# Adaptive layer norm, attention and a gated expert layer on 8 cores: out-projection weights loaded and scaled earlier and on another engine, GpSimd's subtractions moved

## The chip, the cores and the metric

The kernel runs as one launch on the 8 cores of one Trainium2 chip, four cores to a die. Each core has TensorE (PE), VectorE (DVE), ScalarE (ACT), GpSimd (POOL) and SyncE (SP), which here issues the transfers. The time of a run is that of its slowest core, in microseconds (us). The kernel before takes 577.34 us, the median of 3 runs (576.62 to 578.23). The cores don't exchange data: each works on its own half of one batch element, so the slowest core alone sets the time.

## What is computed

One transformer layer with modulation, in float32, for 4 batch elements of 1024 tokens, width 1024 and 16 heads:

```python
mod = (_silu(c) @ wmod).reshape(4, 6, 1, -1)           # sa, ca, ga, sb, cb, gb
ga = (2 * (ga >= 0) - 1) * jnp.maximum(jnp.abs(ga), 0.25)
gb = (2 * (gb >= 0) - 1) * jnp.maximum(jnp.abs(gb), 0.25)
h = _layernorm(x) * (1 + ca) + sa
x = x + ga * attn(h, Wq, Wk, Wv, Wo, bo)               # causal, softmax, 16 heads of 64
h = _layernorm(x) * (1 + cb) + sb
x = x + gb * ffn(h, W, b, lora_A, lora_B, gate_w, gate_b)
# ffn: h @ W.T + b, plus for each token the two best of 8 experts of rank 16,
# weighted by a softmax over their two gate logits
```

## The kernel before

**Precision.** A float32 product is made of three matmuls on operands that are split in two: a high part (a copy in the type fp32r) and a low part (the value minus its high part). So each weight matrix and each activation needs a copy, mostly on ScalarE, and a subtraction, on VectorE or GpSimd. `Wo_hi`, `Wo_lo` are such a pair, and so are `c_hi`, `c_lo` (the attention's output), `Ww_hi`, `Ww_lo` (weights of the last layer with the experts' A and the gates beside them), `LB_hi`, `LB_lo` (the experts' B) and `h_hi`, `h_lo` (called `h2` in the code).

**Stages.** A core computes 4 of the 8 tiles of 128 tokens of one batch element. `attention_phase` loops over 8 pairs of heads (`n`, 0 to 7). Each pair has 11 slots (`j`), written out by hand: in slot j TensorE computes the scores of unit j, transposes the probabilities of unit j-2 and multiplies them by V, and between these it projects Q, K and V of the next pair. VectorE does in slot j: the row maxima (`negmax`), a sum of two context parts (`ctxT`), the scaling of the probabilities by the inverse row sum (`Pb<-Pb,rinv`), the low part of their transposes (`PT_lo`), a step of the modulation sum (`mod_acc`, in slots 0, 2, 4 and 6) and the low part of Q and K. In the last pair (n = 7) there is nothing left to project for a next pair; there TensorE works on the out-projection: `first_part(i)` in slots 3 to 7 sums the products of pairs 0 to 6 with `Wo_hi` for half i of tiles 0 and 1 in `psX`, and VectorE adds each sum to `xt` (`add_part`, "xt<-xt,psX"). TensorE's next `first_part` waits for that addition. `rest_start` (slots 8 to 10) and `rest_end` follow.

**The way to the first part.** The out-projection weights are scaled by the gate `ga` before they are split: load (`load_wo`, four transfers of two of the 8 row blocks each), `Wo_in<-Wo_in,ga` (8 operations of GpSimd), `Wo_hi` (ScalarE, in slots 2 to 4 of the last pair by `WO_PLAN`), `Wo_lo` (GpSimd). `first_part(0)` needs `Wo_hi` of block k for its step k, and `c_lo` of tile 0, which GpSimd computes behind all eight scalings.

**The second stage.** `feed_forward_phase` starts on all engines together. TensorE ends the out-projection of tiles 2 and 3 (`output_projection`), with the transposes of tile 0's normalised rows between (`psH<-identf,xn`). VectorE works in this order: `projection(0)` (adds the out-projection to x and takes statistics), `statistics(0)` (mean and variance, with an inverse root by three Newton steps on 128x1 operands, L208 and L212), `normalize(0)`, two `weight_lo` ("Ww_lo<-Ww_in,Ww_hi"), the same for tile 1, a third `weight_lo`, `norm_lo(0)` ("h_lo<-h2n,h_hi"), `projection(2)`, `projection(3)`. GpSimd adds the bias to tiles 2 and 3 of x and computes five of the eight `Ww_lo`. `feed_forward(0)`, the rest of the program for TensorE, needs all of `Ww_lo` and `LB_lo`, `h_lo` of tile 0 and `projection(2)`, which frees its bank.

**What sets the order.** Each engine runs its instructions in the order in which they are written; semaphores join the engines. There is one transfer queue, SyncE's, and its waits stand in line with its transfers.

## Time and profile before

| | |
|---|---|
| median of 3 runs | 577.34 us (576.62 to 578.23) |
| profiled execution, its own time | 579.07 us |
| its span (slowest core, first to last instruction) | 577.3 us |
| spans of the 8 cores | 568.7 to 577.3 us |
| busy share of the span, slowest core | PE 87%, DVE 71%, ACT 47%, POOL 27% |
| mean granted clock of TensorE, by core | 0.951 to 0.963 of full speed |

The rows below come from this one execution. Times in rows are counted from the core's first instruction. "x4" is a count of merged instructions, the number behind the time is then their sum, and a bracket tells how long the engine stood idle before the row and for whom. The shares of busy time are means over stages of different kinds, so the rows are read stage by stage.

### The profile page before, as it was taken

What the parts mean: (1) busy time and instruction counts of PE and PEld (TensorE: products, weight loads), DVE (VectorE), ACT (ScalarE), POOL (GpSimd) and SP (SyncE); (2) the same over time, 40 slices, a digit from 0 to 9 for tenths busy, and PEclk for the clock granted to TensorE, in tenths of its full rate; (3) what the DMA queues carried; (4) which work ended last, traced back from release to release, by engine and by line L of the source; (5) the groups of instructions that cost most, each with busy time, mean ns of one, the idle gap of its engine ahead of it and who ended that gap; (6) DMA issues with size and microseconds to landing.
All of it is one profiled execution on the core that took longest, in us unless ns stands there. A gap on an engine that the chain in (4) does not pass through costs nothing. (4 is left out here: it accounts for less than half of the span.)

```text
span 577.3 us, 7399 instructions; the slowest of 8 cores (568.7 to 577.3 us)
## 1 busy us (share of the span) xinstructions
PE 502.9 (87%) x2680; PEld 423.0 (73%) x2680; DVE 411.5 (71%) x706; ACT 272.7 (47%) x507; POOL 155.7 (27%) x78
## 2 busy tenths in 40 slices
PE   0577789999999999999999999999829995779995
PEld 0465667878887878887877888887617784679995
DVE  4999457857865975974886884768559739966654
ACT  1557645745655554754654573544635333212220
POOL 1035631111110301301111111107299709301120
PEclk9979897999999999999999999999959998779999
DMA  7995054401602422332252180222960024000001
GB/s 202 328 340 185 1 146 135 154 29 49 202 18 74 141 79 74 96 124 74 73 147 70 14 281 6 71 97 70 285 258 2 1 89 185 1 0 37 2 37 72
DMA packets 16291, 61.33 MB, mean 106 GB/s; under 512 B 2304, under 2 KB 2688, under 8 KB 15232
## 3 DMA queue, kind: packets, MB, share of 16 engines
q1 hardware_dynamic: 16256, 60.87, 32.6%
q8 instruction: 21, 0.34, 0.2%
q14 instruction: 14, 0.11, 0.1%
HBM read 54.57 MB, written 2.10 MB: 98 GB/s over the span
## 5 line engine op out<-in xcount | busy, mean ns | idle before, releaser
L498 POOL TENSOR_TENSOR W_lo<-W_in,W_hi 128x1024 fp32r<-128x1024 f32 x21 | 50.1, 2387 | 253.5 <-ACT W_hi L901 253.5
L606 PE MATMUL psX<-hT_hi,W_hi 128*128 128x512 f32 x280 | 114.9, 410 | 0.0
L606 PE MATMUL psX<-hT_lo,W_hi 128*128 128x512 f32 x280 | 110.5, 395 | 0.0
L606 PE MATMUL psX<-hT_hi,W_lo 128*128 128x512 f32 x280 | 110.4, 394 | 0.0
L827 ACT ACTIVATE PT_hi<-psT 128x512 fp32r<-128x512 f32 (+1 forms) x96 | 47.1, 526 | 65.3 <-PE psT L571 65.0
L1016 DVE TENSOR_SCALAR Pb<-Pb,rinv 128x256 f32<-128x256 f32 (+1 forms) x64 | 61.7, 964 | 0.3
L606 PEld LDWEIGHTS psX<-hT_hi,W_lo 128*128 128x128 f32 x280 | 53.0, 189 | 11.4
L606 PEld LDWEIGHTS psX<-hT_lo,W_hi 128*128 128x128 f32 x280 | 53.3, 190 | 9.1
L606 PEld LDWEIGHTS psX<-hT_hi,W_hi 128*128 128x128 f32 x280 | 53.2, 190 | 8.9
L1024 DVE TENSOR_TENSOR PT_lo<-psT,PT_hi 128x512 fp32r<-128x512 f32 (+1 forms) x96 | 54.2, 591 | 3.4 <-ACT PT_hi L827 3.3
L571 PE MATMUL psT<-identf,Pb 128*128 128x128 f32 x320 | 47.5, 278 | 6.1 <-DVE PT_lo L1024 3.5
L590 PE MATMUL psPV<-PT_hi,Vs 128*128 128x256 f32 x192 | 47.4, 284 | 1.7 <-DVE PT_lo L1024 1.7
L1006 DVE TENSOR_REDUCE negmax<-psA 128x1 f32<-128x256 f32 (+1 forms) x32 | 22.1, 690 | 36.6 <-PE psA L556 36.1
L851 ACT ACTIVATE Zs<-psX 128x512 f32<-128x512 f32 x34 | 20.4, 599 | 56.9 <-PE psX L606 56.9
L1006 DVE TENSOR_REDUCE negmax<-psB 128x1 f32<-128x512 f32 (+1 forms) x32 | 30.4, 950 | 22.9 <-PE psB L556 22.9
L571 PEld LDWEIGHTS psT<-identf,Pb 128*128 128x128 f32 x320 | 36.5, 142 | 12.8 <-DVE Pb L1016 8.6
L591 PE MATMUL psPV<-PT_lo,Vs 128*128 128x256 f32 x192 | 44.8, 281 | 0.0
L590 PEld LDWEIGHTS psPV<-PT_hi,Vs 128*128 128x128 f32 x192 | 36.8, 192 | 3.6 <-DVE PT_lo L1024 3.1
L1068 DVE SCALAR_TENSOR_TENSOR mod_acc<-late_w,c_silu,mod_acc 128x1024 f32<-128x1024 f32 x28 | 39.1, 1396 | 0.1
L591 PEld LDWEIGHTS psPV<-PT_lo,Vs 128*128 128x128 f32 x192 | 36.9, 192 | 0.1
L815 ACT ACTIVATE Pb<-psB,negmax 128x512 f32<-128x512 f32 (+1 forms) x32 | 28.9, 904 | 15.0 <-DVE negmax L1006 15.0
L1480 ACT ACTIVATE h2n<-psH,mod_cols 128x128 f32<-128x128 f32 x32 | 12.0, 456 | 48.6 <-PE psH L1391 48.6
(268 smaller groups left out, 1089.0 us busy)
## 6 DMA issues: line engine op xcount, KB each, us to landing
late_w<-in_wlate SPq DMA_DIRECT2D x32, 512.0 KB, 5.1
W_in<-in_wqkv SPq DMA_DIRECT2D x23, 512.0 KB, 5.0
early_w<-in_wearly SPq DMA_DIRECT2D x16, 512.0 KB, 18.1
Ww_in<-in_w SPq DMA_DIRECT2D x4, 1160.0 KB, 11.0
xn<-in_x SPq DMA_DIRECT2D x8, 512.0 KB, 13.9
Qx<-Qs SPq DMA_DIRECT2D x16, 256.0 KB, 3.7
Wo_in<-in_wo SPq DMA_DIRECT2D x4, 1024.0 KB, 9.0
xt<-in_x SPq DMA_DIRECT2D x4, 512.0 KB, 7.3
```

Source lines behind the costliest of these rows:

```text
L498: pool.tensor_tensor(out=W[1][:, part, :, :], in0=W_in[:, n % 2, :, :], in1=W[0][:, part, :, :].bitcast(F32), op=ALU.subtract).then_inc(w_ ...
L571: last = pe.transpose(psT[i % 2][:, t * P:(t + 1) * P], Pb[:, u % 2, (k0 + t) * P:(k0 + t + 1) * P], identf[:, :])
L590: pe.matmul(psPV[:, q], v, hi[:, k, q], start=k == 0, stop=False)
L591: last = pe.matmul(psPV[:, q], v, lo[:, k, q], start=False, stop=k == tiles - 1)
L606: last = pe.matmul(out, weight, moving, start=i == 0, stop=i == ZMM - 1)
L815: act.activation(Pb[:, u % 2, 0:width], psS[u % 2][:, 0:width], ACT.Exp, bias=negmax[:, u:u + 1], accum_out=rowsum[:, u:u + 1]).then_inc(e ...
L827: act.activation(hi[:, k0:k0 + nk, q:q + P], psT[i % 2][:, 0:nk * P].rearrange("p (k q) -> p k q", q=P), ACT.Copy).then_inc(pthi_done, 1)
L851: act.activation(z_copy(pair, unit)[:, :], psZ[:, :] if pair else first_bank[unit], ACT.Copy).then_inc(zs_done, 1)
L1006: dve.tensor_reduce(negmax[:, u:u + 1], psS[u % 2][:, 0:key_tiles(u) * P], AX.X, ALU.max, negate=True).then_inc(max_done, 1)
L1016: dve.tensor_scalar(Pb[:, u % 2, 0:width], Pb[:, u % 2, 0:width], rinv[:, u:u + 1], None, ALU.mult).then_inc(norm_done, 1)
L1024: dve.tensor_tensor(lo[:, k0:k0 + nk, q:q + P], psT[i % 2][:, 0:nk * P].rearrange("p (k q) -> p k q", q=P), hi[:, k0:k0 + nk, q:q + P].bit ...
L1068: ins = dve.scalar_tensor_tensor(out=acc[:, :], in0=late_w[:, i % 2, :], scalar=c_silu[:, k:k + 1], in1=acc[:, :], op0=ALU.mult, op1=ALU.add)
```

## The change

Four things move.

1. All four loads of `Wo_in` are issued in pair 6 ahead of the last swap of Q's halves; before, two of them came behind it.
2. The eight scalings by `ga` go from GpSimd to VectorE, two each at the end of slots 7 to 10 of pair 6 (`SCALE_SLOTS`). `c_lo` of tiles 0 and 1 goes from GpSimd to slots 2 and 4 of VectorE's last pair (`SPLIT_SLOTS`), and the bias additions to x from slots 2 and 3 to slots 3 and 5 (`BIAS_SLOTS`).
3. In the second stage GpSimd's `Ww_lo` of blocks 1, 3 and 5 waits until tile 0 is normalised and that of block 7 until tile 1 is (`xn_done`). VectorE takes block 6 and both bias additions, and TensorE waits for `LB_lo` only ahead of the experts' matmuls.
4. The remaining loads of `Ww_in` are issued ahead of those of x.

```diff
+SCALE_SLOTS = {7: (0, 1), 8: (2, 3), 9: (4, 5), 10: (6, 7)}
+SPLIT_SLOTS, BIAS_SLOTS = (2, 4), (3, 5)
...
                     sp.wait_ge(z_done, z_count(n + 1, V0 + 1))
-                    load_wo(0)
-                    load_wo(2)
+                    for k in range(0, KT, 2):
+                        load_wo(k)
                 swap_q(n + 1)
...
-            load_wo(4)
-            load_wo(6)
...
-            pool.wait_ge(gates_ready, 1)
-            for k in range(KT):
-                pool.wait_ge(wo_in[k // 2], 16)
-                pool.tensor_tensor(out=Wo_in[:, k, :], in0=Wo_in[:, k, :], in1=ga[:, :], op=ALU.mult
-                                   ).then_inc(wo_scaled, 1)
-            for t in range(2):
-                split_context_lo(pool, t, clo_done)
...
+            def scale_wo(k):
+                dve.wait_ge(wo_in[k // 2], 16)
+                dve.tensor_tensor(Wo_in[:, k, :], Wo_in[:, k, :], ga[:, :], ALU.mult).then_inc(wo_scaled, 1)
...
+                    if n == PAIRS - 2:
+                        for k in SCALE_SLOTS.get(j, ()):
+                            scale_wo(k)
                     if n == PAIRS - 1:
-                        if j in (2, 3):
-                            add_bias(j - 2)
+                        if j in BIAS_SLOTS:
+                            add_bias(BIAS_SLOTS.index(j))
+                        if j in SPLIT_SLOTS:
+                            split_context_lo(dve, SPLIT_SLOTS.index(j), clo_done)
                         for i, pairs in OUT_PLAN.get(j, ()):
                             if DONE[-1] in pairs:
                                 add_part(i)
...
+            for i in range(WW_AHEAD, KT // 2):
+                load_w(i)
             load_x(2)
             load_x(3)
...
-            add_bias(2)
-            add_bias(3)
-            for k in range(KT):
-                if k not in ON_DVE:
-                    weight_lo(pool, k)
+            for k in (1, 3, 5):
+                if k == 1:
+
+                    pool.wait_ge(xn_done, 1)
+                weight_lo(pool, k)
+
+            pool.wait_ge(xn_done, 2)
+            weight_lo(pool, 7)
...
-                pe.wait_ge(ww_ready, KT + 1)
+                pe.wait_ge(ww_ready, KT)
...
+                pe.wait_ge(lb_ready, 1)
                 experts(0)
```

**GpSimd, from the last pairs into the second stage.** Before, its instructions from the weights of Q, K and V on are these:

```order
L498 TENSOR_TENSOR W_lo<-W_in,W_hi 128x1024 x21
L512 TENSOR_TENSOR Wo_in<-Wo_in,ga 128x1024 x8
L353 TENSOR_TENSOR c_lo<-ctxT,c_hi 128x896 x2
L518 TENSOR_TENSOR Wo_lo<-Wo_in,Wo_hi 128x1024 x8
L353 TENSOR_TENSOR c_lo<-ctxT,c_hi 128x896 x2
L221 UNCONDITIONAL_BRANCH
L1347 UNCONDITIONAL_BRANCH
L1357 IOTA iota_i 128x8
L1355 TENSOR_TENSOR xt_62<-xt_62,bo_b 128x1024
L1355 TENSOR_TENSOR xt_63<-xt_63,bo_b 128x1024
L1315 TENSOR_TENSOR Ww_lo<-Ww_in,Ww_hi 128x1160 x5
L1364 TENSOR_TENSOR LB_lo<-LB_in,LB_hi 128x1024
```

Now GpSimd has this between the same two ends:

```order
L499 TENSOR_TENSOR W_lo<-W_in,W_hi 128x1024 x21
L512 TENSOR_TENSOR Wo_lo<-Wo_in,Wo_hi 128x1024 x8
L356 TENSOR_TENSOR c_lo<-ctxT,c_hi 128x896 x2
L223 UNCONDITIONAL_BRANCH
L1349 UNCONDITIONAL_BRANCH
L1355 IOTA iota_i 128x8
L1317 TENSOR_TENSOR Ww_lo<-Ww_in,Ww_hi 128x1160 x4
L1365 TENSOR_TENSOR LB_lo<-LB_in,LB_hi 128x1024
```

Thirteen long operations are gone from it: eight scalings, two `c_lo`, two bias additions and one `Ww_lo`.

**VectorE, last pair, slots 4 and 5.** These are the rows around the first two additions of TensorE's parts; before:

```order
L1016 TENSOR_SCALAR Pb<-Pb,rinv 128x1024
L1024 TENSOR_TENSOR PT_lo_89<-psT,PT_hi_88 128x4x128
L1024 TENSOR_TENSOR PT_lo_89<-psT,PT_hi_88 128x2x128
L1068 SCALAR_TENSOR_TENSOR mod_acc<-late_w,c_silu,mod_acc 128x1024
L1194 TENSOR_TENSOR xt_60<-xt_60,psX 128x512
L1011 RECIPROCAL rinv<-rowsum 128x1
L1006 TENSOR_REDUCE negmax<-psB 128x1
L1031 TENSOR_TENSOR ctxT<-psPV,ctx_lo 64x2x128
L1016 TENSOR_SCALAR Pb<-Pb,rinv 128x256
L1024 TENSOR_TENSOR PT_lo_89<-psT,PT_hi_88 128x4x128 x2
L1194 TENSOR_TENSOR xt_60<-xt_60,psX 128x512
```

The same part of the program with the change, from slot 4's `PT_lo` on:

```order
L1018 TENSOR_TENSOR PT_lo_89<-psT,PT_hi_88 128x4x128
L1018 TENSOR_TENSOR PT_lo_89<-psT,PT_hi_88 128x2x128
L1062 SCALAR_TENSOR_TENSOR mod_acc<-late_w,c_silu,mod_acc 128x1024
L356 TENSOR_TENSOR c_lo<-ctxT,c_hi 128x896
L1192 TENSOR_TENSOR xt_60<-xt_60,psX 128x512
L1005 RECIPROCAL rinv<-rowsum 128x1
L1000 TENSOR_REDUCE negmax<-psB 128x1
L1025 TENSOR_TENSOR ctxT<-psPV,ctx_lo 64x2x128
L1010 TENSOR_SCALAR Pb<-Pb,rinv 128x256
L1018 TENSOR_TENSOR PT_lo_89<-psT,PT_hi_88 128x4x128 x2
L1184 TENSOR_TENSOR xt_61<-xt_61,bo_b 128x1024
L1192 TENSOR_TENSOR xt_60<-xt_60,psX 128x512
```

`c_lo` of tile 1 now stands ahead of the first part's addition, and tile 1's bias ahead of the second's.

**VectorE, second stage.** Before, from the normalisation of tile 0 to the statistics of tile 1:

```order
L1559 TENSOR_SCALAR xn<-xt_60,mean,rstd 128x1024
L1638 CAST iota<-iota_i 128x8
L1315 TENSOR_TENSOR Ww_lo<-Ww_in,Ww_hi 128x1160 x2
L1542 TENSOR_TENSOR xt_61<-xt_61,psB 128x512 x2
L1546 BN_STATS st<-xt_61 128x6 x2
```

Now:

```order
L1565 TENSOR_SCALAR xn<-xt_60,mean,rstd 128x1024
L1644 CAST iota<-iota_i 128x8
L1317 TENSOR_TENSOR Ww_lo<-Ww_in,Ww_hi 128x1160 x2
L1554 TENSOR_TENSOR xt_62<-xt_62,bo_b 128x1024
L1554 TENSOR_TENSOR xt_63<-xt_63,bo_b 128x1024
L1317 TENSOR_TENSOR Ww_lo<-Ww_in,Ww_hi 128x1160
L1544 TENSOR_TENSOR xt_61<-xt_61,psB 128x512 x2
L1548 BN_STATS st<-xt_61 128x6 x2
```

Both bias additions and one more `Ww_lo` now stand ahead of tile 1's projection; a `Ww_lo` behind tile 1's normalisation, with `h_lo` next, is there in both.

## Rows read from the trace of the kernel before

**Rows 1.** Spans and granted clocks of the cores, two of eight.

```profile
core 0: 574.7 us, clock 0.954
...
core 3: 577.3 us, clock 0.951
```

**Rows 2.** The page's slices, 40 equal ones of the span, TensorE's busy tenths.

```profile
PE   0577789999999999999999999999829995779995
```

**Rows 3.** Who waited for whom, microseconds 380 to 515: total, times, longest.

```profile
PE psH L1391 <- DVE xn L1559: 8.7, 1, 8.7
```

**Rows 4.** Timeline of TensorE, last pair and start of the feed-forward: start, us.

```profile
429.50 0.77 PE L712 MATMUL psX<-Wo_hi,c_hi 128*128 128x512 f32 x1 [13.12 <-POOL c_lo L353]
...
508.59 0.66 PE L1408 MATMUL psG<-Ww_hi,h_hi 128*128 128x384 f32 x1 [3.93 <-DVE xt L1542]
```

**Rows 5.** Timeline of GpSimd, last pair.

```profile
414.88 11.51 POOL L512 TENSOR_TENSOR Wo_in<-Wo_in,ga 128x1024 f32<-128x1024 f32 x4 [13.93 <-DMA Wo_in<-in_wo]
...
431.42 22.07 POOL L518 TENSOR_TENSOR Wo_lo<-Wo_in,Wo_hi 128x1024 fp32r<-128x1024 f32 x8
```

**Rows 6.** Busy time by stretch: us, PE, PEld, DVE, ACT, POOL, clock, DMA share, GB/s.

```profile
391.00:408.60 17.60, 16.40 (x94) 13.81 (x93) 13.90 (x16) 8.00 (x15) 9.95 (x4) 1.00 0.33 88
...
432.90:453.40 20.50, 19.99 (x115) 16.43 (x114) 18.53 (x25) 10.00 (x20) 20.50 (x8) 1.00 0.01 2
```

**Rows 7.** Timeline of GpSimd, one scaling in pair 6.

```profile
392.26 3.08 POOL L512 TENSOR_TENSOR Wo_in<-Wo_in,ga 128x1024 f32<-128x1024 f32 x1
```

**Rows 8.** Timeline of VectorE, pair 6, slots 7 and 8.

```profile
392.48 0.60 DVE L1016 TENSOR_SCALAR Pb<-Pb,rinv 128x768 f32<-128x768 f32 x1
...
393.78 2.11 DVE L1016 TENSOR_SCALAR Pb<-Pb,rinv 128x1024 f32<-128x1024 f32 x1
...
396.85 4.65 DVE L1042 SCALAR_TENSOR_TENSOR Qs<-Zs,Qs 64x512 fp32r<-64x512 f32 x2
```

**Rows 9.** Timeline of ScalarE, last pair.

```profile
411.08 0.69 ACT L815 ACTIVATE Pb<-psB,negmax 128x512 f32<-128x512 f32 x1 [1.42 <-DVE negmax L1006]
...
424.36 2.95 ACT L989 ACTIVATE Wo_hi<-Wo_in 128x1024 fp32r<-128x1024 f32 x3
```

**Rows 10.** Timeline of VectorE, last pair.

```profile
409.10 1.29 DVE L1068 SCALAR_TENSOR_TENSOR mod_acc<-late_w,c_silu,mod_acc 128x1024 f32<-128x1024 f32 x1
...
435.18 2.48 DVE L1068 SCALAR_TENSOR_TENSOR mod_acc<-late_w,c_silu,mod_acc 128x1024 f32<-128x1024 f32 x1
437.58 0.68 DVE L1194 TENSOR_TENSOR xt<-xt,psX 128x512 f32<-128x512 f32 x1
```

**Rows 11.** Timeline of VectorE, second stage.

```profile
471.00 0.69 DVE L1542 TENSOR_TENSOR xt<-xt,psX 128x512 f32<-128x512 f32 x1 [4.45 <-PEq L221]
...
475.31 2.26 DVE L208 SCALAR_TENSOR_TENSOR rtmp<-rstd,hvar 128x1 f32<-128x1 f32 x1
...
490.44 3.08 DVE L1559 TENSOR_SCALAR xn<-xt,mean,rstd 128x1024 f32<-128x1024 f32 x1
...
498.37 1.28 DVE L1542 TENSOR_TENSOR xt<-xt,psB 128x512 f32<-128x512 f32 x2
...
504.03 0.81 DVE L1559 TENSOR_SCALAR xn<-xt,mean,rstd 128x1024 f32<-128x1024 f32 x1
504.76 1.36 DVE L1315 TENSOR_TENSOR Ww_lo<-Ww_in,Ww_hi 128x1160 fp32r<-128x1160 f32 x1
506.03 1.22 DVE L1631 TENSOR_TENSOR h_lo<-h2n,h_hi 128x1024 fp32r<-128x1024 f32 x1
```

**Rows 12.** Timeline of GpSimd, second stage.

```profile
479.86 13.12 POOL L1315 TENSOR_TENSOR Ww_lo<-Ww_in,Ww_hi 128x1160 fp32r<-128x1160 f32 x5
```

**Rows 13.** Core 0, timelines of VectorE and TensorE, second stage.

```profile
470.16 0.69 DVE L1542 TENSOR_TENSOR xt<-xt,psX 128x512 f32<-128x512 f32 x1 [4.46 <-PEq L221]
...
488.29 7.57 DVE L1315 TENSOR_TENSOR Ww_lo<-Ww_in,Ww_hi 128x1160 fp32r<-128x1160 f32 x2
...
505.98 0.66 PE L1408 MATMUL psG<-Ww_hi,h_hi 128*128 128x384 f32 x1 [10.57 <-DVE xt L1542]
```

More of the change, by code:

```diff
@@ L329, in attention_phase @@
         wo_in, wo_hi, wo_lo = [sem(f"wo_in{k}") for k in range(KT // 2)], sem("wo_hi"), sem("wo_lo")
+        clo_late = sem("clo_late")
         chi_done, clo_done, clo_last = sem("chi_ahead"), sem("clo_ahead"), sem("clo_last")
@@ L520, in _ @@
             for t in range(2, OWN):
-                split_context_lo(pool, t, clo_done)
+                split_context_lo(pool, t, clo_late)
             pool.wait_ge(wo_lo, KT)
-            pool.wait_ge(clo_done, OWN)
+            pool.wait_ge(clo_late, OWN - 2)
         @block.tensor
@@ L1293, in feed_forward_phase @@
         A0 = E - FC[2][0]
-        ON_DVE = (0, 2, 4)
         LAST_COLUMNS = (FC[0], (FC[2][0], E), FC[1])
         rows_in, last_chain, x_biased = sem("rows_in"), sem("last_chain"), sem("x_biased2")
-        ww_hi, ww_ready = sem("ww_hi"), sem("ww_ready")
+        ww_hi, ww_ready, lb_ready = sem("ww_hi"), sem("ww_ready"), sem("lb_ready")
         iota_done, iota_ready = sem("iota_done"), sem("iota_ready")
@@ L1330, in load_w @@
                 sp.dma_start(Ww_in[:, 2 * i:2 * i + 2, :], w[:, 2 * i:2 * i + 2, :]).then_inc(ww_in[i], 16)
+            for i in range(WW_AHEAD, KT // 2):
+                load_w(i)
             load_x(2)
             load_x(3)
+            sp.dma_start(gate_bb[:, :], gate_b.broadcast_to([P, NE])).then_inc(rows_in, 16)
             sp.dma_start(bw_b[:, :], bw.broadcast_to([P, E])).then_inc(rows_in, 16)
-            sp.dma_start(gate_bb[:, :], gate_b.broadcast_to([P, NE])).then_inc(rows_in, 16)
-            for i in range(WW_AHEAD, KT // 2):
-                load_w(i)
             for t in range(OWN - 1):
@@ L1351, in residual @@
                 pool.tensor_tensor(out=xt[t][:, :], in0=xt[t][:, :], in1=yb[:, :], op=ALU.add).then_inc(y_done, 1)
-            def add_bias(t):
-                pool.wait_ge(x_in[t], 16)
-                pool.tensor_tensor(out=xt[t][:, :], in0=xt[t][:, :], in1=bo_b[:, :], op=ALU.add).then_inc(x_biased, 1)
             pool.iota(iota_i[:, :], pattern=[[1, NE]], base=0, channel_multiplier=0).then_inc(iota_done, 1)
-            add_bias(2)
-            add_bias(3)
-            for k in range(KT):
-                if k not in ON_DVE:
-                    weight_lo(pool, k)
+            for k in (1, 3, 5):
[4 more added lines that the diff above has]
+            weight_lo(pool, 7)
             pool.wait_ge(ww_hi, KT + 1)
             pool.tensor_tensor(out=LB_lo[:, :], in0=LB_in[:, :], in1=LB_hi[:, :].bitcast(F32), op=ALU.subtract
-                               ).then_inc(ww_ready, 1)
+                               ).then_inc(lb_ready, 1)
             for t in range(OWN - 1):
@@ L1548, in projection, with add_bias @@
                 last.then_inc(bn_done, 1)
+            def add_bias(t):
+                dve.wait_ge(x_in[t], 16)
+                dve.tensor_tensor(xt[t][:, :], xt[t][:, :], bo_b[:, :], ALU.add).then_inc(x_biased, 1)
             def statistics(t):
@@ L1639, in _ @@
             dve.wait_ge(iota_ready, 1)
-            weight_lo(dve, ON_DVE[0])
-            weight_lo(dve, ON_DVE[1])
+            weight_lo(dve, 0)
+            weight_lo(dve, 2)
+            add_bias(2)
+            add_bias(3)
+            weight_lo(dve, 4)
             projection(1)
@@ L1644, in _ @@
             normalize(1)
-            for k in ON_DVE[2:]:
-                weight_lo(dve, k)
+            weight_lo(dve, 6)
             norm_lo(0)
```

## The prediction

> **What bounds the kernel now.** I read five views, from coarse to fine. The list of cores first: core 3 is slowest at 577.3 us, core 0 takes 574.7 [rows 1]; both count, since the slower of them after the change sets the time. Then the page's slices: TensorE is at nine tenths nearly throughout, with one hole in slice 32 (about 417 to 430 us) and a second, shallow one from 476 to 505 [rows 2]. So a gain must come out of these two. Third, the waits and TensorE's timeline: in the first hole it stands 13.12 us until 429.50, for GpSimd's `c_lo` [rows 4]; in the second it waits 8.7 us for the first normalised rows [rows 3] and 3.93 us ahead of the feed-forward at 508.59 [rows 4]. Fourth, GpSimd in the first hole: it scales four blocks of `Wo_in` from 414.88 on, for which it had waited 13.93 us on the transfer; `c_lo` stands behind them, and only at 431.42 does `Wo_lo` start, 22.07 us for eight, 2.76 each [rows 5].
>
> Last, VectorE beside GpSimd. From `projection(0)` at 471.00 to tile 0's normalisation at 490.44 it needs 19.44 us; the same instructions for tile 1 take from 498.37 to 504.03, 5.66 us [rows 11]. A Newton step on 128x1 values takes 2.26 us in the first [rows 11], while GpSimd runs operations of 13.12/5 = 2.62 us [rows 12]. So such a VectorE operation waits until GpSimd's current one ends, and then GpSimd's next waits for it. A step of the modulation sum takes 1.29 us with GpSimd silent and 2.48 beside it, yet an addition out of PSUM 0.68 beside it [rows 10]: what waits has two inputs in SBUF, or scales SBUF to SBUF (normalisation: 3.08 against 0.81 [rows 11]). I call these locked operations. The Trainium skill (SBUF — State Buffer, Who interferes with whom) says the same of the pair of ports that the two engines share; by that rule, which the rows bear out, the change's scalings, `c_lo` and bias additions on VectorE are all of the locked kind.
>
> **The first hole, step by step.** *Pair 6.* Eight scalings join VectorE's slots 7 to 10. No row shows one there; the nearest below is `h_lo`, same size, alone, 1.22 us [rows 11], the nearest above 7.57/2 = 3.8 us, somewhat larger and beside GpSimd [rows 13]. GpSimd has nothing to do there any more, since its next instruction, `Wo_lo`, waits for a `Wo_hi` of the last pair; that excludes the upper end, and I take 1.22: 8 x 1.22 = 9.8 us. From 391.0 to 408.6 VectorE idles 17.60 - 13.90 = 3.7 us [rows 6], and gets back what it lost beside GpSimd: 2.11 - 0.81 = 1.3 for a scaling of `Pb`, and as much for each of the two operations on Q [rows 8, 11], 3.9 in all. It enters the last pair 9.8 - 3.7 - 3.9 = 2.2 us late; TensorE, which waits for its results with some room, about 1 us late. That room is the cover; without it the full 2.2 is lost. SP's queue passes four transfers ahead of Q's swap instead of two. The swap waits for the operations on Q, which end about 401.5 (396.85 + 4.65 [rows 8]), so the queue has long been through with the weights, and this costs nothing.
>
> *Slots 1 to 4 of the last pair.* `c_lo` of tile 0 needs no GpSimd now, and `first_part(0)` is held by ScalarE. It does exp, `Wo_hi` and `c_hi` without a pause from 411.08 and began `Wo_hi` of block 2 at 424.36 [rows 9], after a wait for VectorE of some 3 us that a bias addition had caused. That wait goes, the 2.2 us come on top: block 2 is ready at about 424.5. TensorE works on it then, where before it only began block 0 at 429.50 [rows 4] and block 2 two microseconds later: 7 us ahead, and as much at the end of the part.
>
> *Where most of that goes.* GpSimd's `Wo_lo` now starts when `Wo_hi` of block 0 is there, near 419 instead of 431, so its stream lies beside VectorE's slots 3 to 7. In slots 4 to 7 before, VectorE was busy 18.53 of 20.50 us [rows 6], so there is no room. Slot 4 has three locked operations instead of two, `c_lo` of tile 1 being new; each now meets a GpSimd operation of about 2.25 us. From 425.4: 3 x 2.25 of waiting + 0.8 + 1.2 + 1.1 of work = 435.3. Then comes the addition that frees `psX`; it stood at 437.58 [rows 10]. So the 7 us have become 2.3. Late next is `first_part(1)`. TensorE idles some 4 us before it, and behind such a pause its first matmul is slow (0.66 us after 3.93 us of idling [rows 4]); slot 5 adds a bias addition of 1.2 ahead of the next `psX` addition. From slot 6 on VectorE meets the end of the stream earlier than before and regains some. I take 2.0 us. Bounds: 0.4, if the slow matmuls and the bias addition add up, and 7.0, if the locked operations of slot 4 meet gaps of GpSimd.
>
> **The second hole.** Time 0 is the start of the stage, 471.00. Statistics and normalisation of tile 0 now run with GpSimd silent: the like block took 5.66 and the normalisation 0.75, and tile 0's is done at 6.4. Then the two engines share the lock in turns until VectorE's list up to tile 1 is through: GpSimd's three `Ww_lo` at 2.5 (2.62 less the overlap) and VectorE's three at 1.3 and two bias additions at 1.15 [rows 11, 12]: 6.6 + 7.5 + 3.9 + 2.3 = 20.3. Core 0 shows the turns: two such `Ww_lo` beside GpSimd take 7.57, that is 2 x (2.5 + 1.3) [rows 13]. Tile 1's block with GpSimd silent: + 5.66 = 26.0, normalised at 26.7. Then `Ww_lo` of block 6 (1.3), a turn of GpSimd (block 7, 2.5), `h_lo` (1.15), `projection(2)` (1.3): 33.0. TensorE is through with the out-projection near 23 and waits. Before, it started at 508.59 - 471.00 = 37.6 on core 3 [rows 4, 11] and at 505.98 - 470.16 = 35.8 on core 0 [rows 13]. The saving is 4.6 and 2.8 us; it was 13.8 in the statistics alone, and the difference is what three operations taken over from GpSimd cost VectorE, and the turns. `LB_lo` comes later, behind a wait now placed ahead of the experts, some 15 us into the feed-forward, and is covered. The transfers of x, now behind the weights, are needed only at 14, so they are covered too.
>
> **Sum.** Core 3: 577.3 - 2.0 - 4.6 = 570.7. Core 0: 574.7 - 2.0 - 2.8 = 569.9. Core 3 stays slowest, and the profiled execution of 579.07 would become 572.5. The median is 1.7 below that execution, which gives 570.8; if the slowest core of a usual run saves like core 0, it gives 577.34 - 4.8 = 572.5. I predict 571.3 us.
>
> **Rivals.** (a) *The first hole really closes*: the full 7.0 stays. For it: phases decide how long a locked operation waits, and before, slot 4 lost only some 1.2 us. Against: the stream has moved onto the slots with more locked work. 577.34 - 7.0 - 4.6 = 565.7. (b) *The first hole only moves*: nothing of it is kept, TensorE waits for `psX` as long as it waited for `c_lo`. For it: VectorE's 18.53 of 20.50. 577.34 less 4.6 or 2.8 = 572.7 to 574.5. (c) *GpSimd gets ahead of VectorE behind tile 1's normalisation*: then `LB_lo` too goes ahead of `h_lo`, a further 2.6 us, the start is at 35.6 and the second hole gives 2.0 or 0.2: 573.3 to 575.1. Against it, GpSimd's operation at 392.26 took 3.08 us and VectorE's scaling 0.2 us later its plain 0.60 [rows 7, 8], so VectorE, which goes from one operation to the next at once, gets the lock. The Trainium skill, in the same section, has the one that is issued first block the other; by that rule GpSimd would have won at 392.26, so this case's rows disagree with it there, and I go by the rows. (d) *The other side, slower*: the third of the four loads lands after VectorE has reached its scaling in slot 9, at about 404. The scaling then holds the last sum and K's low part, behind which the last pair's scores wait. Each microsecond by which it lands after 404 is one more on 571.3; from 410 on the change is slower than before, and a landing at 414 gives 581. Against it: issued at about 384, the loads have 20 us until then, and GpSimd was already at a scaling at 392.26 [rows 7]. (e) The pieces cancel: no change.
>
> **Chances.** The forecast, 569 to 573.5: 0.50. (a) 0.16. (b) 0.16. (c) 0.08. (d) 0.05. (e) 0.05. One measurement of this kernel can tell 0.3%, 1.7 us, from no change: faster 0.87, within 0.07, slower 0.06. The range leaves out (d), (e) and the outer ends of (a) and (c): 565.8 to 575.3; the likeliest case alone has 569 to 573.5.
>
> **What would show it.** VectorE's scalings of `Wo_in` near 1.2 us each. TensorE at block 2 near 424 to 425, then a new wait of some 4 us for "xt<-xt,psX" in slot 5, and the first `psX` addition near 435. If that wait is missing, (a) holds. In the second stage Newton steps of 0.2 us, the first normalisation 6.4 us after the start, the feed-forward at 33.0; at 35.6 it is (c). Most likely to be wrong is how GpSimd's stream and VectorE's slots 3 to 7 interleave, since each locked operation waits between nothing and 2.3 us.

## The result, and the profile after

The changed kernel takes 568.79 us, the median of 4 runs (567.95 to 571.11), beside 577.24 for the kernel before (4 runs, 576.62 to 578.23): a ratio of 0.9858, 95% interval 0.9826 to 0.9891. The forecast was 571.3, so the gain of 8.5 us is 2.5 more than forecast. The profiled execution took 569.05 us. Comparisons below use executions in which all cores were granted a like clock; on one chip many were not, and where a count of runs is given below it is of those.

The list of cores after the change, slowest and fastest of eight:

```profile
core 1: 566.2 us, clock 0.962
...
core 6: 562.2 us, clock 0.968
```

The page's 40 slices of the slowest core: TensorE's busy tenths and, below, its granted clock.

```profile
PE   0577889999999999999999999999868999489995
...
PEclk9979897999999999999999999999977999979999
```

The deep hole of [rows 2], the slice at 2, is now a 6 between two 8s (the slices beside it were 8 and 9 before); the shallow one (5, 7, 7) has become one slice at 4. To size both I cut each core's execution at the same instructions. "Mark" is VectorE's row maximum of slot 7 of pair 6, the last one ahead of anything that the change touches. Medians of 8 cores, with the range where it is over 0.3 us:

| us | before | after |
|---|---|---|
| mark to the last pair's first row maximum | 17.3 (16.7 to 20.4) | 19.3 |
| to the first `psX` addition | 28.2 (26.9 to 29.6) | 23.6 |
| to the fourth | 15.2 (15.1 to 16.3) | 16.6 (15.6 to 16.7) |
| to the second stage's start | 16.6 (15.5 to 18.2) | 15.6 |
| mark to the second stage's start | 77.2 (75.4 to 80.6) | 75.1 (74.1 to 75.2) |
| from there to tile 0 normalised | 21.8 (15.4 to 22.5) | 6.5 |
| from there to the feed-forward | 36.8 (35.8 to 37.6) | 32.9 |
| feed-forward to the end | 68.3 (67.4 to 68.9) | 67.9 (67.6 to 68.4) |

The row "mark to the second stage's start" is the one to look at. The median core gains 2.1 us, but the time is the slowest core's: core 3 took 80.0, and no core of the changed kernel takes more than 75.2. Core 3 before against core 1 after, first to last row: 80.0 - 75.1 = 4.9 in the first hole, 37.6 - 32.8 = 4.8 in the second, 0.3 behind it, and 391.0 - 389.9 = 1.1 ahead of the mark, where nothing was changed: 11.1, the difference of the two spans, 577.3 and 566.2.

**The first hole after.** VectorE, core 1, timeline (start, us, then a bracket with idle time and its releaser):

```profile
392.45 2.35 DVE L1174 TENSOR_TENSOR Wo_in<-Wo_in,ga 128x1024 f32<-128x1024 f32 x2
...
394.90 0.75 DVE L1010 TENSOR_SCALAR Pb<-Pb,rinv 128x1024 f32<-128x1024 f32 x1
...
396.61 1.40 DVE L1036 SCALAR_TENSOR_TENSOR Qs<-Zs,Qs 64x512 fp32r<-64x512 f32 x2
...
424.95 1.37 DVE L1010 TENSOR_SCALAR Pb<-Pb,rinv 128x1024 f32<-128x1024 f32 x1
426.24 1.01 DVE L1018 TENSOR_TENSOR PT_lo<-psT,PT_hi 128x512 fp32r<-128x512 f32 x2
427.17 2.47 DVE L1062 SCALAR_TENSOR_TENSOR mod_acc<-late_w,c_silu,mod_acc 128x1024 f32<-128x1024 f32 x1
429.57 3.25 DVE L356 TENSOR_TENSOR c_lo<-ctxT,c_hi 128x896 fp32r<-128x896 f32 x1
432.74 0.67 DVE L1192 TENSOR_TENSOR xt<-xt,psX 128x512 f32<-128x512 f32 x1
```

A scaling takes 1.18 us, and the operations on `Pb` and Q, 2.11 and 4.65 in [rows 8], take 0.75 and 1.40. In slot 4 three locked operations, `Pb`, `mod_acc` and `c_lo`, wait for GpSimd, whose stream starts at 417.07, 14.4 us earlier than in [rows 5] (13.2 us earlier when both are counted from the core's own mark):

```profile
417.07 5.13 POOL L512 TENSOR_TENSOR Wo_lo<-Wo_in,Wo_hi 128x1024 fp32r<-128x1024 f32 x2 [42.70 <-ACT Wo_hi L983]
422.71 18.08 POOL L512 TENSOR_TENSOR Wo_lo<-Wo_in,Wo_hi 128x1024 fp32r<-128x1024 f32 x6 [0.51 <-ACT Wo_hi L983]
```

TensorE on the same core: the 13.12 us of [rows 4] are now waits of 0.67, 3.47 and 2.31 us, the second for a `Wo_hi`, the third for the addition behind `c_lo`. The last row is the feed-forward's start.

```profile
417.43 0.47 PE L706 MATMUL psX<-Wo_hi,c_hi 128*128 128x512 f32 x1 [0.67 <-DVE c_lo L356]
...
422.69 0.79 PE L706 MATMUL psX<-Wo_hi,c_hi 128*128 128x512 f32 x1 [3.47 <-ACT Wo_hi L983]
...
433.47 0.50 PE L706 MATMUL psX<-Wo_hi,c_hi 128*128 128x512 f32 x1 [2.31 <-DVE xt L1192]
...
497.82 0.66 PE L1409 MATMUL psG<-Ww_hi,h_hi 128*128 128x384 f32 x1 [9.01 <-DVE xt L1544]
```

**The second hole after.** VectorE again, from a Newton step to `projection(2)`:

```profile
469.27 0.22 DVE L210 SCALAR_TENSOR_TENSOR rtmp<-rstd,hvar 128x1 f32<-128x1 f32 x1
...
470.62 0.81 DVE L1565 TENSOR_SCALAR xn<-xt,mean,rstd 128x1024 f32<-128x1024 f32 x1
...
471.55 7.66 DVE L1317 TENSOR_TENSOR Ww_lo<-Ww_in,Ww_hi 128x1160 fp32r<-128x1160 f32 x2
479.22 4.77 DVE L1554 TENSOR_TENSOR xt<-xt,bo_b 128x1024 f32<-128x1024 f32 x2
483.91 1.35 DVE L1317 TENSOR_TENSOR Ww_lo<-Ww_in,Ww_hi 128x1160 fp32r<-128x1160 f32 x1
...
490.83 0.81 DVE L1565 TENSOR_SCALAR xn<-xt,mean,rstd 128x1024 f32<-128x1024 f32 x1
491.55 1.36 DVE L1317 TENSOR_TENSOR Ww_lo<-Ww_in,Ww_hi 128x1160 fp32r<-128x1160 f32 x1
492.83 3.65 DVE L1637 TENSOR_TENSOR h_lo<-h2n,h_hi 128x1024 fp32r<-128x1024 f32 x1
```

and GpSimd beside it:

```profile
471.52 10.25 POOL L1317 TENSOR_TENSOR Ww_lo<-Ww_in,Ww_hi 128x1160 fp32r<-128x1160 f32 x3 [6.44 <-DVE xn L1565]
491.72 3.68 POOL L1317 TENSOR_TENSOR Ww_lo<-Ww_in,Ww_hi 128x1160 fp32r<-128x1160 f32 x1 [9.95 <-DVE xn L1565]
```

The turns can be read off: two `Ww_lo` in 7.66 = 2 x (2.5 + 1.3), a bias addition with the third turn, and behind tile 1 one turn of block 7 ahead of `h_lo`, which is why that takes 3.65.

### The profile page after: what moved, and what is told of

It is laid out like the page before. It is cut to its first block and busy times, and to the rows that moved or that the text cites. A ratio compares the mean times of both kernels' runs of the same rounds, so it can differ in the third digit from the quotient of the medians.

```text
span 566.2 us, 7404 instructions; the slowest of 8 cores (562.2 to 566.2 us)
## 1 busy us (share of the span) xinstructions
PE 501.2 (89%) x2680; PEld 421.7 (74%) x2680; DVE 411.0 (73%) x719; ACT 272.9 (48%) x507; POOL 126.7 (22%) x65
## 5 line engine op out<-in xcount | busy, mean ns | idle before, releaser
L1010 DVE TENSOR_SCALAR Pb<-Pb,rinv 128x256 f32<-128x256 f32 (+1 forms) x64 | 58.2, 909 | 0.3
L845 ACT ACTIVATE Zs<-psX 128x512 f32<-128x512 f32 x34 | 20.4, 599 | 56.9 <-PE psX L600 56.9
L1000 DVE TENSOR_REDUCE negmax<-psB 128x1 f32<-128x512 f32 (+1 forms) x32 | 30.4, 950 | 23.3 <-PE psB L550 23.2
L565 PEld LDWEIGHTS psT<-identf,Pb 128*128 128x128 f32 x320 | 37.1, 143 | 13.4 <-DVE Pb L1010 9.3
L585 PE MATMUL psPV<-PT_lo,Vs 128*128 128x256 f32 x192 | 45.2, 283 | 0.0
L584 PEld LDWEIGHTS psPV<-PT_hi,Vs 128*128 128x128 f32 x192 | 37.1, 193 | 3.6 <-DVE PT_lo L1018 3.3
L809 ACT ACTIVATE Pb<-psA,negmax 128x256 f32<-128x256 f32 (+1 forms) x32 | 22.1, 691 | 24.9 <-DVE negmax L1000 24.9
## 6 DMA issues: line engine op xcount, KB each, us to landing
early_w<-in_wearly SPq DMA_DIRECT2D x16, 512.0 KB, 18.7
```

What stands on the lines that cost most here:

```text
L565: last = pe.transpose(psT[i % 2][:, t * P:(t + 1) * P], Pb[:, u % 2, (k0 + t) * P:(k0 + t + 1) * P], identf[:, :])
L584: pe.matmul(psPV[:, q], v, hi[:, k, q], start=k == 0, stop=False)
L585: last = pe.matmul(psPV[:, q], v, lo[:, k, q], start=False, stop=k == tiles - 1)
L809: act.activation(Pb[:, u % 2, 0:width], psS[u % 2][:, 0:width], ACT.Exp, bias=negmax[:, u:u + 1], accum_out=rowsum[:, u:u + 1]).then_inc(e ...
L845: act.activation(z_copy(pair, unit)[:, :], psZ[:, :] if pair else first_bank[unit], ACT.Copy).then_inc(zs_done, 1)
L1000: dve.tensor_reduce(negmax[:, u:u + 1], psS[u % 2][:, 0:key_tiles(u) * P], AX.X, ALU.max, negate=True).then_inc(max_done, 1)
```

## The experiments

The theory: the change works by its parts as forecast, a first stage without the chain of scalings and a second one in which VectorE and GpSimd take turns; but the first stage is worth more than 2.0 us to the time, since it makes all cores alike. The rival: it is worth 2.0, and the surplus lies elsewhere.

### Each stage alone

The first stage of the change, with the whole of `feed_forward_phase` as before; its GpSimd part, against the changed kernel:

```diff
-            for k in (1, 3, 5):
-                if k == 1:
-
-                    pool.wait_ge(xn_done, 1)
-                weight_lo(pool, k)
-
-            pool.wait_ge(xn_done, 2)
-            weight_lo(pool, 7)
+            add_bias(2)
+            add_bias(3)
+            for k in range(KT):
+                if k not in ON_DVE:
+                    weight_lo(pool, k)
```

> The first stage of the changed kernel with the second stage of the kernel before. Theory (two holes that add up): the second stage starts where it does with the change, near 465 us, and the feed-forward again 35.8 to 37.6 us after that instead of 32.9, so the time is 568.8 + 2.9 to 4.7 = 571.7 to 573.5. Newton steps of tile 0 take over 2 us again. Rival (the second hole costs nothing, since TensorE has other work in it): 568 to 570.

No comparison of times came out of this run. Its stages did: 75.1 or 74.1 us from the mark to the second stage, as after the change, and 34.5 to 37.1 from there to the feed-forward. It was run again, with the changed kernel beside it:

> The first stage of the change with the second stage of before, once more, for its time, which the first try did not settle. From the stages: the slowest core starts the second stage 75.1 us after pair 6's slot 7 instead of 80.0, and the second stage costs 34.5 to 37 us up to the feed-forward as before. Theory 'the first stage is worth more than 2.0 us, since it makes all cores alike': 4 to 5 us less than before, 572 to 573.5. Rival 'it is worth the 2.0 us of the forecast': 575 to 576.

> The kernel after, unchanged, as a yardstick for the two beside it: 568 to 570, each core's stretch from pair 6's slot 7 to the second stage's start 74.1 or 75.1 us, the feed-forward 32.9 us behind that.

On this chip the kernel before took 578.44 (median of 8 runs, 577.48 to 580.07), the first stage alone 573.23 (5 runs, 570.31 to 573.85), ratio 0.9883 [0.9852, 0.9913], and the whole change 569.02 (5 runs, 568.77 to 570.59), 0.9833 [0.9813, 0.9852]. By the medians the first stage gives 5.2 us and the second a further 4.2. The ratio, which is not the quotient of these medians (0.991), puts the first stage higher, at 6.8 us with an interval of 5.0 to 8.6, and the whole change at 9.7. So the split is known only to within 2 us or so, but the rival is out: 2.0 us less would be 576.4 on this chip, and the interval ends at 573.4. Part of the first stage's gain shows in the second, whose code is as before: in the profile of this run of the first stage alone the feed-forward starts 35.3 us after it on the median core, where the kernel before has 36.8.

The second stage alone, with the first as before; GpSimd's part of the first, against the changed kernel:

```diff
+            pool.wait_ge(gates_ready, 1)
+            for k in range(KT):
+                pool.wait_ge(wo_in[k // 2], 16)
+                pool.tensor_tensor(out=Wo_in[:, k, :], in0=Wo_in[:, k, :], in1=ga[:, :], op=ALU.mult
+                                   ).then_inc(wo_scaled, 1)
+            for t in range(2):
+                split_context_lo(pool, t, clo_done)
```

> The first stage of the kernel before with the second stage of the changed one. Theory (two holes that add up): the wait for c_lo is there as before, 13 us, and the feed-forward starts 32.9 us after the stage instead of 35.8 to 37.6; 577.2 - 2.9 to 4.7 = 572.5 to 574.3. Rival (the first hole is what all depends on): 576 to 578.

Measured 572.00, 572.46 and 572.96; the kernel before took 577.12 on that chip (median of 5 runs, 575.24 to 578.85), so 4.7 us less. The feed-forward starts 32.9 us after the stage on every core, and the way to the stage spreads from 75.8 to 81.0 us.

### Where the spread between cores comes from

In the kernel before, the cores part where the second half of `Wo_in` lands. GpSimd's timeline in the kernel before, the first scaling of that half, first on core 1 and then on core 7; the mark lies at 388.9 and 390.0:

```profile
409.56 11.48 POOL L512 TENSOR_TENSOR Wo_in<-Wo_in,ga 128x1024 f32<-128x1024 f32 x4 [12.29 <-DMA Wo_in<-in_wo]
...
415.99 11.61 POOL L512 TENSOR_TENSOR Wo_in<-Wo_in,ga 128x1024 f32<-128x1024 f32 x4 [14.83 <-DMA Wo_in<-in_wo]
```

That is 20.7 us behind the mark on core 1 and 26.0 on core 7. The queue, whose transfers stand behind the last swap of Q, issued this load at:

```profile
401.36 1.02 SPq L438 DMA_DIRECT2D Wo_in<-in_wo  x2
...
404.54 1.92 SPq L438 DMA_DIRECT2D Wo_in<-in_wo  x2
```

12.5 and 14.5 us behind the mark. So 2.0 of the 5.3 us are there when the load is issued, behind the swap, and the other 3.3 come between issue and use. Cores 1, 2, 5 and 6 start this scaling at 20.7 to 21.4 and reach the second stage after 75.4 to 76.0 us; cores 0, 3, 4 and 7 start it at 23.9 to 26.0 and need 78.4 to 80.6. Moving the loads alone tests it:

```diff
                     sp.wait_ge(z_done, z_count(n + 1, V0 + 1))
-                    load_wo(0)
-                    load_wo(2)
+                    for k in range(0, KT, 2):
+                        load_wo(k)
...
-            load_wo(4)
-            load_wo(6)
```

> The kernel before with one edit: all four loads of Wo_in ahead of the last swap of Q; the scalings and c_lo stay on GpSimd. Theory (the hole was GpSimd's wait of 13.9 us for the third and fourth load): GpSimd goes through its eight scalings from 390 on at 2.8 us each, until about 413, and c_lo of tile 0 is there at about 415.5, before TensorE asks for it; VectorE has locked operations beside GpSimd in slots 9 and 10, and no c_lo of its own. The second stage starts 4 to 7 us earlier than before, and the time is 570 to 573.5. Rival (the move to VectorE is needed): GpSimd beside VectorE delays Q and K by as much as is gained, 575 to 578.

Measured 575.53 and 575.66, 1.5 us less than the median of the kernel before on that chip. Its own runs spread from 575.24 to 578.85, so the time shows no gain for certain, and the rival's 575 to 578 holds. The way from the mark to the second stage is 76.1 to 77.9 us: the spread has gone from 5.2 to 1.8, yet the median only from 77.2 to 77.0. The rows show why. GpSimd now scales all eight blocks in pair 6:

```profile
390.62 20.89 POOL L510 TENSOR_TENSOR Wo_in<-Wo_in,ga 128x1024 f32<-128x1024 f32 x8 [15.43 <-DMA Wo_in<-in_wo]
```

and VectorE waits for it there, on Q as before and now on K too:

```profile
397.20 4.65 DVE L1040 SCALAR_TENSOR_TENSOR Qs<-Zs,Qs 64x512 fp32r<-64x512 f32 x2
...
408.28 3.78 DVE L1043 TENSOR_TENSOR Ks<-Zs,Ks 64x512 fp32r<-64x512 f32 x2 [0.24 <-ACT Ks L860]
```

The first hole is shorter (24.3 us from the first row maximum to the first addition, instead of 28.2), and 4.2 us are paid for it in pair 6 (21.5 instead of 17.3). VectorE pays for the same scalings with 19.3: there the engine matters.

### What the scalings cost VectorE

```diff
-                dve.tensor_tensor(Wo_in[:, k, :], Wo_in[:, k, :], ga[:, :], ALU.mult).then_inc(wo_scaled, 1)
+                dve.tensor_tensor(Wo_in[:, k, 0:8], Wo_in[:, k, 0:8], ga[:, 0:8], ALU.mult).then_inc(wo_scaled, 1)
```

> The kernel after, with VectorE's eight scalings of Wo_in cut to 8 of 1024 columns each; the rest of Wo_in stays unscaled, so this kernel leaves out most of that product, and its time shows what the scalings cost in pair 6. In the profile after, the last pair's first row maximum comes 19.3 us behind that of pair 6's slot 7; in the kernel before it was 17.3 on the median core. Theory 'the 9.4 us of scalings delay the last pair by about 2 us and all of it is on the path': the 19.3 becomes 16.5 to 17.5, the stretch to the second stage's start 72 to 73.5 instead of 75.1, the time 2 to 3 us less than that of the kernel after. Rival 'the delay is taken up by ScalarE's chain of Wo_hi copies in slots 1 to 4': the row maximum is earlier, but the stretch stays at 74 to 75.1 and the time within 1 us.

Measured 565.99 (5 runs, 565.56 to 566.73), 3.0 us less than the whole change on the same chip. VectorE on core 2, whose mark is at 389.6:

```profile
392.19 0.23 DVE L1174 TENSOR_TENSOR Wo_in<-Wo_in,ga 128x8 f32<-128x8 f32 x2
...
405.77 0.42 DVE L1000 TENSOR_REDUCE negmax<-psA 128x1 f32<-128x256 f32 x1 [0.44 <-PE psA L550]
```

The row maximum comes at 16.2 instead of 19.3, and every later stretch is unchanged (23.6, 16.6, 15.6 us). All 3.1 us reach the second stage's start; ScalarE's `Wo_hi` takes up nothing. The edit takes 8.5 us out of VectorE (9.7 us of scalings become 1.3), and 3.1 come back: the rest, nearly two thirds, had fitted into its idle time.

### The order inside slots 4 and 5

```diff
+                        for i, pairs in OUT_PLAN.get(j, ()):
+                            if DONE[-1] in pairs:
+                                add_part(i)
                         if j in BIAS_SLOTS:
                             add_bias(BIAS_SLOTS.index(j))
                         if j in SPLIT_SLOTS:
                             split_context_lo(dve, SPLIT_SLOTS.index(j), clo_done)
-                        for i, pairs in OUT_PLAN.get(j, ()):
-                            if DONE[-1] in pairs:
-                                add_part(i)
```

> The kernel after, with one thing moved: in VectorE's slots 4 and 5 of the last pair the addition of TensorE's part ('xt<-xt,psX') stands ahead of c_lo of tile 1 and ahead of tile 1's bias addition, where the change put it behind them. In the profile after, TensorE waits 2.31 us for that addition behind c_lo, which takes 3.25 us beside GpSimd. Theory 'the wait for psX in slot 5 lies on the path': the first addition ends about 3.2 us earlier, the wait is gone, and the stretch from slot 7 of pair 6 to the start of the second stage goes from 75.1 to 72.5 to 74 us; in all 566.5 to 568 beside 568.8. Rival 'TensorE has other work in those slots and the time comes back as a wait for c_lo of tile 1 in first_part(2), or for the softmax': 75.1 as before, no difference of the time over 0.2%.

One of its runs can be compared: 567.95. The first addition comes 3.1 us earlier (20.5 instead of 23.6), and the wait of 2.31 us in slot 5 is gone. TensorE on core 3 has these instead:

```profile
435.28 0.41 PE L565 MATMUL psT<-identf,Pb 128*128 128x128 f32 x2 [0.98 <-DVE PT_lo L1018]
...
444.11 0.50 PE L706 MATMUL psX<-Wo_hi,c_hi 128*128 128x512 f32 x1 [1.51 <-DVE xt L1192]
```

0.98 + 1.51 = 2.49 us in the place of 2.31. The fourth addition follows 18.7 us after the first instead of 16.6, so 2.1 of the 3.1 us come back: VectorE beside GpSimd's stream leaves little else, and a hole closed in one slot opens in the next. The theory's 72.5 to 74 us to the second stage are not reached, but 1.0 us is kept. The way is 74.0 or 74.1 us on all eight cores here, and again on all eight with the reordered second stage (the last run below). In the six profiles that have the changed first stage with its scalings whole and the addition in its place behind `c_lo`, 32 of 48 cores take 75.1 us and 16 take 74.1. The 1.0 us is TensorE's clock, behind the wait in slot 5. The changed kernel, core 1, which takes 75.1, and core 0, which takes 74.1 (columns as in [rows 6]):

```profile
434.50:438.50 4.00, 4.00 (x12) 3.14 (x11) 4.00 (x4) 0.39 (x2) 4.00 (x3) 0.57 0.01 2
```

```profile
434.80:438.80 4.00, 4.00 (x24) 3.43 (x23) 4.00 (x5) 0.78 (x3) 4.00 (x3) 1.00 0.01 2
```

Each of the 32 cores has such a fall, from 43.6 to 45.2 us behind the mark, and none of the 16. The wait before it is 2.1 to 2.6 us on all 48, so it doesn't always bring the fall; with 0.7 to 1.1 us of waiting left there, as in this run, none of 16 cores has it. The theory that the whole wait was on the path has fallen; what it cost was this 1.0 us, on two cores of three.

### The second stage: silence, turns, order

Silence alone, in the kernel before: one wait ahead of GpSimd's bias additions.

```diff
+            pool.wait_ge(xn_done, 1)
             add_bias(2)
             add_bias(3)
```

> The kernel before with one edit: in the second stage GpSimd waits for tile 0's normalised rows ahead of its bias additions; nothing changes engine. Theory (what is not done beside tile 0 is done beside tile 1): tile 0 is normalised 6.4 us after the start instead of about 20, but GpSimd then has 20 us of long operations, and tile 1's Newton steps take 2.6 us each instead of 0.2; the feed-forward starts 33 to 37 us after the stage, and the time is 573 to 578. Rival (the statistics of tile 0 alone are what is late): the feed-forward starts as soon as TensorE is through and VectorE has its 13.8 us back, at 24 to 27; time 566 to 569.

Measured 573.05, 573.85 and 574.62, 3.3 us less than the kernel before on that chip (577.12) by the middle one. Tile 0 is normalised after 6.5 us on every core, and the feed-forward starts at 34.6 instead of 36.8. GpSimd's seven operations now lie beside tile 1's statistics; VectorE, core 1:

```profile
484.46 2.46 DVE L196 SCALAR_TENSOR_TENSOR dm<-mean,st 128x4 f32<-128x4 f32 x1
```

So most of this stage's gain comes from the silence (2.2 of 3.9 us), at an edit of one line. The other 1.7 belong to the rest of the change in this stage: the work taken over by VectorE, which leaves GpSimd little enough to be silent for tile 1 too, the later wait for `LB_lo` and the loads of `Ww_in` ahead of x. No run tells these apart. The Trainium skill (SBUF — State Buffer, Who interferes with whom) says that a VectorE instruction with two inputs in SBUF contends with one of GpSimd that reads SBUF. The trace agrees, even for operations of four columns: 2.46 us for "dm<-mean,st" here, and 0.16 with GpSimd silent in the next run (465.51 there).

The turn ahead of `h_lo`:

```diff
-            pool.wait_ge(xn_done, 2)
+            pool.wait_ge(x_biased, 2)
             weight_lo(pool, 7)
+            pool.wait_ge(h2lo_done, 1)
```

> The kernel after, with GpSimd's two last subtractions of the second stage moved: Ww_lo of block 7 waits only for both bias additions of VectorE instead of tile 1's normalisation, and LB_lo waits for h_lo of tile 0. So nothing of GpSimd should stand between VectorE's last Ww_lo and h_lo. Theory 'VectorE and GpSimd take the lock in turns, and the turn that block 7 takes ahead of h_lo costs 2.4 us' (h_lo takes 3.65 us after, beside it): h_lo takes 1.2 us, the feed-forward starts 30.4 us after the stage's start instead of 32.9, the time is 2.0 to 2.5 us less. But block 7 now takes its turn ahead of tile 1's block, so the rival 'the turn is only moved to another place of VectorE's list': start at 32.9, no difference.

The feed-forward starts at 30.4 us on every core. GpSimd and then VectorE on core 4:

```profile
481.79 3.75 POOL L1317 TENSOR_TENSOR Ww_lo<-Ww_in,Ww_hi 128x1160 fp32r<-128x1160 f32 x1 [2.30 <-DVE xt L1555]
491.84 2.37 POOL L1366 TENSOR_TENSOR LB_lo<-LB_in,LB_hi 128x1024 fp32r<-128x1024 f32 x1 [6.30 <-DVE h_lo L1638]
```

```profile
465.51 0.16 DVE L198 SCALAR_TENSOR_TENSOR dm<-mean,st 128x4 f32<-128x4 f32 x1
...
481.63 1.35 DVE L1317 TENSOR_TENSOR Ww_lo<-Ww_in,Ww_hi 128x1160 fp32r<-128x1160 f32 x1
...
484.22 1.29 DVE L1549 BATCH_NORM_STATS2 st<-xt 128x6 f32<-128x512 f32 x2
...
490.55 1.22 DVE L1638 TENSOR_TENSOR h_lo<-h2n,h_hi 128x1024 fp32r<-128x1024 f32 x1
```

Block 7 waited 1.2 us for VectorE's third `Ww_lo`, and its turn ended at 485.5 beside tile 1's additions out of PSUM and `BATCH_NORM_STATS2`, which don't wait for GpSimd. `h_lo` takes 1.22 us. The turn is saved, not moved. In time the interval is wide, a ratio to the kernel before of 0.9856 [0.9789, 0.9923] with 565.57 as the lowest. From the second stage's start to the end, six cores of the profile take 98.0 to 98.8 us, where the changed kernel takes 100.1 to 101.0; the other two, at a granted clock of 0.94 and 0.95, take 104. So the stage shows the 2.5 us, some 2 of them last to the end on those six cores, and the time doesn't show it yet.

The order of the list:

```diff
-            weight_lo(dve, 0)
-            weight_lo(dve, 2)
+            projection(1)
+            for k in (0, 2, 4, 5, 6, 7):
+                weight_lo(dve, k)
             add_bias(2)
+            projection(2)
+            norm_lo(0)
             add_bias(3)
-            weight_lo(dve, 4)
-            projection(1)
             statistics(1)
             normalize(1)
-            weight_lo(dve, 6)
-            norm_lo(0)
-            projection(2)
```

> The kernel after, with the second stage's lists changed: GpSimd computes only blocks 1 and 3 of Ww_lo, then LB_lo once a bias addition is done; VectorE does tile 1's projection first, then six Ww_lo, one bias addition, projection(2), h_lo of tile 0, and only then the statistics and normalisation of tile 1. Theory 'what stands in VectorE's list ahead of h_lo and projection(2) sets the start of the feed-forward': list of 6.5 (tile 0), 1.3, six Ww_lo of 1.36 with two or three turns of 2.5, 1.2, 1.3 and 1.2 is 24 to 27 us, so the feed-forward starts 24 to 27 us after the stage's start instead of 32.9, which makes the time 6 to 9 us less, 560 to 563. Rival 'the wait only moves into the feed-forward', because rows of tile 1 come later: the stretch from the feed-forward's start to the end grows from 67.9 by as much, and the time stays within 2 us of 568.8.

Measured 557.10 to 558.91 in 4 runs, a ratio to the kernel before of 0.9671 [0.964, 0.9701], less than the 560 to 563 expected. VectorE, core 7, whose stage starts at 465.54:

```profile
474.65 10.26 DVE L1317 TENSOR_TENSOR Ww_lo<-Ww_in,Ww_hi 128x1160 fp32r<-128x1160 f32 x6
...
488.67 1.21 DVE L1633 TENSOR_TENSOR h_lo<-h2n,h_hi 128x1024 fp32r<-128x1024 f32 x1
```

and TensorE, which ends the out-projection at 488.6:

```profile
489.98 0.41 PE L1405 MATMUL psG<-Ww_hi,h_hi 128*128 128x384 f32 x1 [1.43 <-issue]
```

The feed-forward starts 24.4 or 24.5 us after the stage on every core, 8.4 less than after the change, and the stretch behind it is 66.7 instead of 67.9 (66.74 and 67.85), shorter and not longer: tile 1's statistics now lie beside TensorE's work on tile 0. It beats both kernels, and by the ratios (0.9833 for the change, 0.9671 here) it gains about as much again as the change. With the parts' additions moved as well:

> The second stage's lists as in the run before this one and, beside them, the part's addition ahead of c_lo of tile 1 and of tile 1's bias addition in slots 4 and 5 of the last pair. Theory: both savings add up, 558 to 562. Rival: the part's addition gives nothing, and the time is that of the reordered second stage alone.

Measured 555.94 to 558.97 in 4 runs, 0.9664 [0.9626, 0.9703]: the same as the reordered stage alone within the intervals. The expected sum of two savings isn't there; the 1.0 us of slots 4 and 5 shows in the stages (74.0 or 74.1 us on every core) and is too small for the times.

## Why the prediction was right, and where it missed

The measured 568.79 lies within the stated 565.8 to 575.3 and has the forecast direction, but it is 0.2 below the likeliest case's 569 to 573.5. The second hole was forecast by its mechanism and its size. Of the first hole the mechanism was read rightly and the size was not. The forecast's 571.3 itself stands between its own 570.8 and 572.5 with no weight given.

*Read right.* Which operations wait for GpSimd; VectorE's price of the scalings (1.18 us each, forecast 1.22); the landing of the loads (no scaling on VectorE has a wait ahead of it); TensorE at block 2 at 422.69, that is 32.8 us behind the mark where 33.5 was forecast; the new wait for "xt<-xt,psX" in slot 5 (2.31 us, where some 4 was forecast); in the second stage 6.5 us to the first normalisation (6.4), 32.9 to the feed-forward (33.0). Rival (c), at 35.6, is out: with block 7 moved it is 30.4, so exactly one turn stood ahead of `h_lo`. By the issue rule of the Trainium skill (SBUF — State Buffer, Who interferes with whom) the engine that issues first holds the pair; behind tile 1 VectorE was 0.17 us ahead (491.55 against 491.72), so this run agrees with the rule and with my reading of the rows alike and can't part them. Rival (d) is out with the landing, and (b) since more than nothing of the first hole is kept. (a) fails by its own mark, since the wait in slot 5 is there; in size the first hole lies between the forecast and (a), nearer to (a) by the medians.

*The term that was mis-sized: the first hole, 2.0 us; measured 5.2 by the medians of the first stage alone, and 4.9 from core 3 before to core 1 after.* Three steps of it missed.

1. "I take 2.0 us" was right for a median core (77.2 to 75.1) and wrong for the slowest. The forecast started from core 3 but gave it only what VectorE's order gives every core. It left out that core 3 was also one of the four on which the second half of `Wo_in` came late, and that with the loads ahead of the swap this lateness goes. Rows of the other cores would have shown it. "Core 3 stays slowest" fell with it: core 1 is. Of the 2.8 us by which core 3 was behind the median core (80.0 and 77.2), some 1.0 lie ahead of the first additions, where the late half of `Wo_in` acts, and 1.6 in the tail of step 3.
2. "3 x 2.25 of waiting". The three locked operations of slot 4 waited some 0.6, 1.2 and 2.1 us, 3.9 in all: an operation waits only for what is left of GpSimd's, and work that needs no lock, here 1.01 us of `PT_lo`, covers some of it; ahead of it GpSimd itself had stood 0.51 us for a `Wo_hi`. With that the first addition came 42.9 us behind the mark instead of the forecast's 435.3 - 391.0 = 44.3, though the pair began no earlier.
3. The tail, from the fourth addition to the second stage's start, was in no term. It took 18.2 us on core 3 before and 15.6 after. Two stretches of the kernel before, core 3, and two of the changed one, core 1 (us, busy time of PE, PEld, DVE, ACT, POOL, clock, DMA share, GB/s):

```profile
455.00:459.00 4.00, 3.13 (x25) 2.63 (x24) 3.31 (x6) 1.39 (x3) 3.06 (x2) 1.00 0.00 0
459.00:463.00 4.00, 4.00 (x16) 3.36 (x16) 0.85 (x3) 0.00 (x0) 0.00 (x0) 0.59 0.01 4
```

```profile
452.00:456.00 4.00, 4.00 (x32) 3.68 (x31) 2.02 (x5) 1.39 (x3) 0.00 (x0) 1.00 0.00 0
456.00:460.00 4.00, 4.00 (x27) 3.61 (x26) 0.42 (x1) 0.76 (x2) 0.00 (x0) 1.00 0.01 4
```

TensorE stood 0.87 us there for a `PT_lo`, which came late behind a scaling of `Pb` of 2.50 us (0.76 after the change), since GpSimd's late stream still ran (3.06 us busy); then the granted clock fell to 0.59, near the lower level of 1.2 GHz. After the change GpSimd is silent by then, TensorE has no pause, and the clock stays at 1.00. No run tried this pause alone, but the other cores bear on it. The three profiles with the first stage of the kernel before have 24 cores: on 9 there is no such pause and the tail is 15.5 us, on 9 there is the pause at the full clock and it is 16.6, and on 6 the clock falls behind the pause and it is 18.2 or 19.7. So the pause goes with 1.1 us, and the fall, which was seen only behind it, with a further 1.6 or 3.1, in 6 cases of 15. That core 3 was among them in the profile which the forecast starts from was chance; without the fall it would have taken some 575.7 us, still the longest.

One step missed the other way: TensorE was to come out of pair 6 about 1 us late, the rest of the 2.2 being covered. Against core 3 before, the last pair's first row maximum is 1.7 us later (19.3 against 17.6), and without the scalings all of their 3.1 us reach the end. The cover counted on was not there.

Two readings of the prediction need a word. The deep hole is in slice 30 of 40 (418.5 to 433.0 us), not 32. And the 3 us for which ScalarE had waited on VectorE go back to a transfer of x, for which the bias addition itself stood idle; VectorE, core 3, before:

```profile
419.69 1.86 DVE L1186 TENSOR_TENSOR xt<-xt,bo_b 128x1024 f32<-128x1024 f32 x1 [3.74 <-DMA xt<-in_x]
```

So moving this addition from slot 2 to slot 3 took a wait for a transfer out of VectorE's list. What it gave of the first stage's gain is open, since no run has it alone.

In the second hole the saving on core 3 was forecast at 4.6 and is 4.8 by the stages, 4.2 to 4.7 in time.
